# One more pair of row tiles per body scaled on ScalarE instead of VectorE, in the second gather of a graph network

### What does this kernel compute?

```python
x = x + _L1_gnn_ref(_layernorm(x, axis=-1), src, dst, L1_gnn_W, L1_gnn_a_src, L1_gnn_a_dst)

def _L1_gnn_ref(h, src, dst, W, a_src, a_dst):
    n = h.shape[0]
    z = jnp.einsum('ni,hio->nho', h, W)
    e_src = jnp.einsum('nho,ho->nh', z, a_src)
    e_dst = jnp.einsum('nho,ho->nh', z, a_dst)
    e = jax.nn.leaky_relu(e_src[src] + e_dst[dst], negative_slope=0.01)
    m = segment_max(e, dst, num_segments=n)
    e_exp = jnp.exp(e - m[dst])
    denom = segment_sum(e_exp, dst, num_segments=n)
    alpha = e_exp / denom[dst]
    msg = alpha[:, :, None] * z[src]
    out = segment_sum(msg, dst, num_segments=n)
    return out.reshape(n, N_HEADS * OUT_DIM)
```

### What does the change do?

`BYV`, the number of pairs of a body whose rows VectorE scales, goes from 2 to 1. ScalarE then scales three pairs of a body, with 24 activations instead of 16. The waits of TensorE and the table of row positions that ScalarE reads follow from the constant. VectorE reads two fewer words of its own table per body, as it no longer needs the position of the second pair's rows.

```diff
@@ -31,7 +31,7 @@
 SPREAD = 40.0
 MSTEPS = 6
 LAG = 2
-BYV = 2
+BYV = 1
 UG = 2
@@ -1151,7 +1151,7 @@
             def attend(n, j, i):
                 half, b3 = j % 2, j % 3
                 first, end = isinstance(n, int) and n == 0, isinstance(n, int) and n == BODIES - 1
-                v = words_of(nc, where_tab, 0 if first else n * HALF - LAG, HALF if first else HALF + LAG, mybir.EngineType.DVE)
+                v = words_of(nc, where_tab, 0 if first else n * HALF - LAG, HALF - LAG if first else HALF, mybir.EngineType.DVE)
                 if first:
                     v = (*(None,) * LAG, *v)
                 dve.wait_ge(dls_ready, n + 1)
```

### What did one profiled run look like?

The page is one execution under the profiler, slowest core; times in us unless marked ns, Lnnn a source line. Parts: engine busy times, 40 slices in busy tenths (PEclk is TensorE's granted clock), DMA queues, the critical chain, the costliest instruction groups (busy, mean ns, idle before and its releaser), DMA issues.

```text
span 5158.0 us, 99862 instructions
## 1 busy us (share of the span) xinstructions
PE 3523.6 (68%) x16584; PEld 2464.0 (48%) x16585; DVE 3206.8 (62%) x10591; ACT 1570.1 (30%) x6173; POOL 3367.6 (65%) x3535
## 2 busy tenths in 40 slices
PE   3666666666666666879985666666666666665698
PEld 2444444444444444446664444544444454444357
DVE  5666666656666566773345666666666666666774
ACT  3110000000000000442134555555555555554232
POOL 3777777777777777014336777777777777776550
PEclk9888888878788788969997878777777777778898
DMA  5333333333333333000015555555555555554001
GB/s 163 104 104 104 104 104 105 104 105 104 104 104 104 104 104 104 5 17 1 0 36 155 159 158 158 162 158 158 158 162 158 158 161 155 161 162 131 1 0 50
DMA packets 218827, 560.54 MB, mean 109 GB/s; under 512 B 61555, under 2 KB 90485, under 8 KB 218430
## 3 DMA queue, kind: packets, MB, share of 16 engines
q0 software_dynamic: 151520, 417.33, 28.9%
q10 hardware_dynamic: 29952, 109.07, 6.2%
q1 hardware_dynamic: 36958, 30.73, 1.9%
HBM read 536.64 MB, written 20.26 MB: 108 GB/s over the span
## 4 chain that ended last, share of the span: by engine, by line
POOL 59%; issue 20%; PE 15%; DVE 3%; SPq 1%; DMA 0%; ACT 0%; DVEq 0%; POOLq 0%; ACTq 0%
POOL A L678 30%; POOL G L627 29%; PE PB L1737 3%; PE PB L1750 3%; PE PB L1937 2%; PE PB L1862 2%; PE PB L1869 2%; PE PB L1682 1%; PE PB L1774 1%; PE PB L1873 0%; POOL HST L687 0%; DVE XH L1196 0%; DVE BS L752 0%; DVE PB L870 0%; PE PB L1710 0%
## 5 line engine op out<-in xcount | busy, mean ns | idle before, releaser
L678 POOL DMA_INDIRECT A<-zTab,A x1564 | 1536.7, 983 | 544.0 <-issue 543.5
L627 POOL DMA_INDIRECT G<-hTab,A x1564 | 1493.0, 955 | 519.0 <-issue 476.1
L1640 PE MATMUL PB<-G,S 128*128 x3328 | 1215.2, 502 | 727.8 <-DVE A L827 292.1
L1640 PEld LDWEIGHTS PB<-G,S 128*128 128x128 f32 x3328 | 730.5, 243 | 915.3 <-issue 829.2
L1830 PE MATMUL PB<-G,w 128*128 128x260 f32 x1664 | 668.2, 542 | 485.7 <-DVE A L1149 200.3
L1542 ACT ACTIVATE G<-A,G 128x64 f32 x3328 | 816.9, 333 | 19.9 <-issue 11.2
L837 DVE TENSOR_TENSOR A<-A,PB 128x384 f32 x832 | 458.9, 552 | 574.9 <-PE PB L1642 572.7
L1830 PE MATMUL PB<-G,S 128*128 128x260 f32 x1664 | 579.1, 498 | 201.8 <-DVE G L1174 198.7
L825 DVE TENSOR_SCALAR S<-iota,DLS,WS 128x128 f32<-128x128 f32 x1664 | 597.6, 359 | 182.8 <-issue 83.9
L1830 PEld LDWEIGHTS PB<-G,w 128*128 128x128 f32 x1664 | 399.6, 262 | 624.1 <-DVE A L1149 298.9
L1353 ACT ACTIVATE DLS<-A 128x4 f32 (+1 forms) x416 | 85.4, 205 | 1792.2 <-PE PB L1642 1788.1
(11 more groups left out here) (332 smaller groups left out, 3707.6 us busy)
## 6 DMA issues: line engine op xcount, KB each, us to landing
rows<-dlTab ACTq DMA_DIRECT2D x104, 512.0 KB
HST<-dlTab ACTq DMA_DIRECT2D x104, 512.0 KB
G<-hTab,A POOLq DMA_INDIRECT x1564
A<-zTab,A POOLq DMA_INDIRECT x1564
zTab<-G SPq DMA_DIRECT2D x49, 130.0 KB, 1.9
hTab<-G SPq DMA_DIRECT2D x49, 128.0 KB, 1.7
XH<-in_x_dram SPq DMA_DIRECT2D x3, 2048.0 KB, 15.9
out_dram<-XH SPq DMA_DIRECT2D x48, 128.0 KB
```

The lines of the kernel that those rows point to most:

```text
L627: pool.indirect_dma_start(GU[:, j * UB * SUB + c, :], None, hTab, bass.IndirectOffsetOnAxis(ap=SRCT[:, u * UB * SUB + c:u * UB * SUB + c + ...
L678: pool.indirect_dma_start(R2[:, j * UB * SUB + c, :], None, zTab, bass.IndirectOffsetOnAxis(ap=SRCT[:, u * UB * SUB + c:u * UB * SUB + c + ...
L1640: nc.tensor.matmul(PB[g][:, 0:D], S[:, g, b, :], G[:, ds(row + b * D, D)], start=(b == 0), stop=(b == SUB - 1))
```

### What were the times without the change?

| | |
|---|---|
| median of 3 executions | 5161.63 us (5156.61 to 5162.16) |
| the profiled execution: its time, its span | 5159.8 us, 5158.0 us |
| TensorE busy | 3523.6 us (68%) |
| VectorE busy | 3206.8 us (62%) |
| ScalarE busy | 1570.1 us (30%) |
| GpSimd busy | 3367.6 us (65%) |
| granted TensorE clock, mean | 0.817 |

### What was expected?

GpSimd's 1564 gathers were taken to bound the second gather, unchanged by the change; only the drain reaches the end: 5161.6 + 4, about 5165 us, range 5156 to 5174.

### Faster or slower?

About level: a run takes 0.15% less time than it did.

| | kernel before | changed kernel |
|---|---|---|
| median (lowest to highest), 22 runs of each | 5156.98 us (5154.08 to 5162.72) | 5150.64 us (5143.20 to 5159.16) |
| ratio, 95% interval | | 0.9985 (0.9979 to 0.9992) |
| profiled execution: its time, its span | 5159.8 us, 5158.0 us | 5154.19 us, 5152.4 us |

The changed kernel is faster by 6.3 us, 0.15%. The median of the kernel before over 22 runs is 4.7 us lower than that of the three shown above.

The account below looks back on a forecast made before the run.

Parts of the forecast that it names:

- The gathers do set the stage: Second gather: GpSimd sets the pace, so the stage stays as long as its 1564 gathers.
- GpSimd never waits for a ring slot: Second gather: GpSimd's idle time is all issue gap; slots are freed some 2 us later, but no gather waits for one.
- ScalarE had room: Second gather: eight more activations add about 1.97 us a body, against 2.9 us a body idle for landed rows.
- The drain: After the last gather: the last two bodies' scalings on ScalarE each grow by 1.97 us, about +4 us at the end.
- the long gathers: Second gather: mean 985 ns against 0.95 us undisturbed, put to VectorE's comparisons; their number doesn't change, so given nothing.
- the 0.69 us that VectorE gains in a body: Second gather: one scaling of 687 ns leaves VectorE in each body; claimed to be off the path.
- shorter gathers with VectorE less busy: Second gather: what faster would need; 10 ns off each of 1564 would be 16 us; faster by over 0.2% given 0.07.

### Why was the prediction wrong?

**What it got right.** The gathers do set the stage, GpSimd never waits for a ring slot, and ScalarE had room: its wait for landed rows fell from 240.0 us in 82 bodies to 124.0 us in 83, with the eight more activations of each body in it. None of that reached the path. The drain was forecast to grow by 4 us, since ScalarE scales the last two bodies behind the last gather; it grew by 3.5 us, from 17.55 to 21.05 us, and the two bodies' scalings took 5.83 and 5.84 us instead of 4.10 and 3.92.

**The step that failed.** The prediction took the long gathers (985 ns in the mean against 0.95 us undisturbed) from VectorE's comparisons, whose number does not change, and gave the change in them nothing; the 0.69 us that VectorE gains in a body were called off the path. They are on it: the multiply itself holds gathers. One that starts while a multiply with both inputs in SBUF runs stands still until that is nearly over. With the multiplies' second factor read from PSUM instead of SBUF, with just as many of them and just as long, the kernel before took 5123.94 us instead of 5157.40 (the median of its 14 runs beside these), and its gathers summed to 1500.1 us instead of 1536.7. With the one multiply left by the change also left out, the changed kernel took 5121.53 us instead of 5150.64. So of the 57.2 us by which the gathers of the kernel before exceed their median, 44.5 us are the multiplies' by the traces. The comparisons do hold gathers, but for 10.3 us only, and an equal number of them is not an equal cost: in the changed kernel they hold 16.1 us.

**The main cause of the measured time.** The kernel gained 6.3 us (5156.98 to 5150.64 us) because its gathers got shorter: fewer of them stand under a VectorE multiply that has both inputs in SBUF. The multiplies held 44.5 us in the profile before and 31.3 and 21.6 us in two profiles of the changed kernel, and the gathers summed to 1536.7, 1532.0 and 1522.1 us. Part of this is given back by the drain (3.5 us) and by the comparisons (from 10.3 us to 16.1 in both profiles). Taking away the second multiply of each body, with ScalarE's work as before, brought 17.0 us (5140.39 against 5157.40 us); the changed kernel is 10.3 us slower than that. Of those, 3.8 us are the drain (17.2 against 21.05 us), and more of the remaining multiplies fall on gathers: 65 held gathers and 19.1 us there, 114 and 31.3 us, or 81 and 21.6 us, in the changed kernel. This is not a fixed price for ScalarE's added work, though. With that work added and both multiplies kept, the kernel took 5153.74 us against 5157.40, which is no measurable difference, so the second multiply is worth 17.0 us with the old work of ScalarE and some 3 us with the new.

**Why half the multiplies did not bring half of 44.5 us.** The second multiply starts 1.33 us after the first, which is about the time from one gather's start to the next, and the first has then already put the gathers off. It held 119 gathers but cost only 9.3 us; the first cost 35.2 us. The change removed the cheap one. In the profiled pair the gathers' sum moved so: first multiply 35.2 to 31.3 us, second 9.3 us to none, all else 12.7 to 21.1 us, together 57.2 to 52.5 us. In the changed kernel's second profile it was 42.5 us.

**The sum.** The gathers lost 4.7 us in a profile of the changed kernel that took 5154.19 us and 14.6 us in one that took 5145.88 us, both against the one profile of the kernel before. The median, 5150.64 us, lies between; halfway the gathers lose 9.7 us (an estimate from these two), the drain gives back 3.5 us, and 6.2 us remain, against 6.3 measured. That this is so close is luck: the profile of the kernel before, 5159.8 us, lies 2.8 us above its median, and the stretches outside the second gather differ by 3.4 and 1.1 us between the first two profiles. The forecast of 5165 us missed by 14.4 us: 4.7 us of that is the starting point, a median of three runs at 5161.63 us where 22 runs have 5156.98, the other 9.7 us are the 3.4 us from there up to 5165 and the 6.3 us gained.

**The other side as the prediction put it.** It named shorter gathers with VectorE less busy, at 10 ns apiece, as what faster would need. That was the right form, with a chance of 0.07 given to it, but a busy VectorE was not the reason: with the factor in PSUM VectorE was as busy and the gathers 24 ns shorter (959 against 983). In the two profiles of the changed kernel a gather is 3 and 10 ns shorter in the mean (983 to 980 and 973 ns).

**What stays open.** Why the remaining multiply costs less when ScalarE scales only two pairs was not settled. Nor was why the comparisons hold more when the second multiply is gone or reads PSUM: they have 10.3 us in the kernel before and 11.9 us with ScalarE's work added and both multiplies kept, but 14.5 to 17.8 us in five of the other six profiles; in the sixth, with the multiply started later, 12.3 us and the short score instructions 10.6 us. Starting the multiply later gave 5146.26 us beside 5149.35 us for the changed kernel, and their intervals against the kernel before overlap.

### What carries over to other kernels?

Where GpSimd's indirect gathers set the pace, look at their durations one by one, not at the mean alone: a mean of 983 ns over a median of 946 was 57 us here, and the timeline beside the long ones names the instruction that holds them. VectorE work can then be on the path however idle VectorE is: here a multiply with two SBUF inputs above all, and the comparisons for less. Reading one input of the multiplies from PSUM took 33.5 us off, moving half of them to ScalarE only 6.3 us, as what one such instruction costs depends on what stands ahead of it and on what takes its place over the gathers. Effects of two engines meeting by timing do not add up either: measure both parts of a change, alone and together. And three runs are few here: their median was 4.7 us above that of 22, almost as much as the change gained.

### What did the runs show of the hardware?

- A gather that starts 0.04 us or more after a `tensor_tensor` of VectorE with both inputs in SBUF (128x512, 0.69 us) stands still until that ends, less 0.127 us: 1.39 us instead of 0.95 in the case shown, and so with all 235 such gathers of the kernel before. The Trainium skill, "SBUF — State Buffer", § Who interferes with whom, says that a VectorE instruction with two SBUF inputs contends with a GpSimd instruction that reads SBUF, and that the order of issue decides who blocks. The trace agrees on the first: with one input in PSUM none of 153 such gathers was held. On the second it agrees in one direction: in the changed kernel none of the 78 multiplies that began within 0.6 us after a gather's start held it, though two of 141 in the kernel before did, by 0.68 us. In the other direction it shows no blocking: those 78 multiplies began while the gather was running and took 0.69 us, as the others did.
- VectorE's `tensor_scalar` comparisons, which have one tensor input in SBUF, held gathers by the same rule, 166 for 10.3 us in the kernel before, mostly by under 0.1 us each. No run took them away or changed them, so this rests on the times in the traces alone.
- Executions scatter by different amounts: the changed kernel's 22 runs spread over 16 us and two profiles of it have 114 and 81 held gathers, while the same kernel without its multiply spread over 0.8 us (4 runs). That the multiplies make the scatter is not shown: the kernel before, with more of them, spread over 8.6 us (22 runs), and the one with the factor in PSUM, where no multiply holds a gather, over 6.0 us (4 runs).
